# Transfers, banks and products reordered in a Transformer layer on eight cores

**Trace summary.** The page is one execution under the profiler, slowest core; times in us unless marked ns, Lnnn a source line. Parts: engine busy times, 40 slices in busy tenths (PEclk is TensorE's granted clock), DMA queues, the critical chain, the costliest instruction groups (busy, mean ns, idle before and its releaser), DMA issues.

```text
span 3248.1 us, 75959 instructions; the slowest of 8 cores (3223.6 to 3248.1 us)
## 1 busy us (share of the span) xinstructions
PE 2625.3 (81%) x29547; PEld 1044.7 (32%) x29620; DVE 888.3 (27%) x1172; ACT 2299.2 (71%) x2970; POOL 89.4 (3%) x111
## 2 busy tenths in 40 slices
PE   4667778768888888888888898888888887876888
PEld 2323333333332332333333233333333322222333
DVE  4344552671111111111121111111212110106654
ACT  2211112447999899899989989989998999992332
POOL 2000000000000000000000000000000030001110
PEclk9888889979999999999999999999999999998899
DMA  8645455105221222122122112112212231003111
GB/s 177 170 124 156 156 149 150 53 10 126 93 77 43 80 80 79 52 81 79 46 87 79 53 68 78 66 67 79 79 53 80 80 87 33 2 2 52 52 52 52
DMA packets 66362, 258.44 MB, mean 80 GB/s; under 512 B 8674, under 2 KB 25186, under 8 KB 47076
## 3 DMA queue, kind: packets, MB, share of 16 engines
q1 hardware_dynamic: 53060, 232.02, 21.1%
q0 software_dynamic: 12960, 21.57, 4.3%
HBM read 228.73 MB, written 46.40 MB: 85 GB/s over the span
## 4 chain that ended last, share of the span: by engine, by line
ACT 35%; PE 31%; issue 15%; DMA 8%; DVE 8%; ACTq 1%; SPq 1%; DVEq 0%
ACT PT L1021 34%; DMA XS<-x_all 7%; PE PS L733 7%; PE PS L751 5%; PE PS L783 3%; DVE MI L428 3%; PE PS L760 2%; PE PS L879 2%; DVE bst L319 2%; PE PS L846 2%; PE PS L615 2%; PE PS L896 2%; PE PS L659 2%; PE PS L904 2%; DVE ST L401 1%
## 5 line engine op out<-in xcount | busy, mean ns | idle before, releaser
L1021 ACT ACTIVATE PT<-PS 128x820 bf16<-128x820 f32 x2560 | 2009.1, 851 | 183.4 <-PE PS L733 145.5
L733 PE MATMUL PS<-QT,KT 64*128 64x410 bf16 x5120 | 868.6, 340 | 306.2 <-ACT PT L1021 298.0
L751 PE MATMUL PS<-PT,VP 128*32 128x410 bf16 x10240 | 681.1, 343 | 7.3 <-DVE MI L448 5.2
L733 PEld LDWEIGHTS PS<-QT,KT 64*128 64x128 bf16 x5120 | 282.7, 93 | 1051.4 <-issue 1043.8
L760 PE MATMUL PS<-PT,eg 128*1 128x410 bf16 x5120 | 442.3, 335 | 0.0
L478 DVE TENSOR_SCALAR KT<-PS,bias_s 128x512 bf16<-128x512 f32 x112 | 84.1, 751 | 957.0 <-PE PS L783 957.0
L615 PE MATMUL PS<-VP,XT 128*128 128x512 bf16 x1008 | 255.8, 415 | 99.3 <-DVE ST L401 60.0
L783 PE MATMUL PS<-XT,XS 128*32 128x512 bf16 x3584 | 271.1, 378 | 0.0
L751 PEld LDWEIGHTS PS<-PT,VP 128*32 128x32 bf16 x10240 | 155.3, 94 | 249.4 <-issue 249.4
L615 PEld LDWEIGHTS PS<-VP,XT 128*128 128x128 bf16 x1024 | 106.3, 105 | 246.5 <-issue 147.0
L448 DVE COPY MI<-PS 128x410 f32<-128x410 f32 x40 | 23.3, 583 | 521.7 <-PE PS L760 521.7
(11 more groups left out here) (103 smaller groups left out, 1430.3 us busy)
## 6 DMA issues: line engine op xcount, KB each, us to landing
XT<-xT_d SPq DMA_DIRECT2D x116, 1024.0 KB, 4.8
XS<-x_all SPq DMA_DIRECT2D x16, 2048.0 KB, 15.1
xT_d<-XT SPq DMA_DIRECT2D x16, 1024.0 KB, 10.1
vP_d<-ST SPq DMA_DIRECT2D x16, 1024.0 KB, 7.0
VP<-vP_d SPq DMA_DIRECT2D x8, 2048.0 KB, 7.8
XS<-x_all SPq DMA_DIRECT2D x16, 512.0 KB, 3.9
y<-XS SPq DMA_DIRECT2D x16, 512.0 KB, 2.6
vw_d<-PT SPq DMA_DIRECT2D x4, 1024.0 KB, 11.2
```

Source lines behind the costliest of these rows:

```text
L733: i = e.matmul(bank(2 * (n % 2) + h)[:, 0:CW], KT[r:r + 64, k0:k0 + 128], QT[r:r + 64, q0:q0 + CW], start=True, stop=True, tile_position=( ...
L751: e.matmul(bank(4)[32 * q:32 * q + 32, 0:CW], VP[:, v0:v0 + 32], PT[:, p0:p0 + CW], start=(j == 0), stop=(j == NJ - 1), tile_position=(0, ...
L1021: e.activation(out=PT[:, 2 * CW * slot:2 * CW * (slot + 1)].rearrange("p (h t) -> p h t", h=2), in_=bank(2 * (n % 2), 2).rearrange("p (h t ...
```

**Starting point.**

| | span us | TensorE busy us | VectorE busy us | ScalarE busy us | granted clock |
|---|---|---|---|---|---|
| whole | 3248.1 | 2625.3 | 888.3 | 2299.2 | 0.956 |
| sweep, 40 to 190 us | 150 | 98.55 | 58.94 | 40.75 | 0.84 |
| sweep, 190 to 470 us | 280 | 197.08 | 141.79 | 46.05 | 0.85 |
| end of the sweep, 470 to 520 us | 50 | 36.20 | 13.22 | 3.44 | 0.90 |
| local attention, 520 to 740 us | 220 | 161.41 | 130.52 | 91.17 | 0.85 |
| global attention, 1010 to 1280 us | 270 | 233.00 | 44.73 | 246.20 | 1.00 |
| last pair of heads, 2680 to 2930 us | 250 | 194.91 | 29.76 | 234.56 | 0.99 |
| FFN, 2930 to 3248 us | 318 | 253.58 | 178.82 | 100.60 | 0.89 |

**Reference program.**

```python
def attn(x):                       # x = layernorm(input), 2 x 8192 x 1024, 16 heads of 64
    v = x @ w_v + b_v
    wq, wk = split(x @ w_wqk + b_wqk)          # local attention, windows of 64 tokens
    wout = softmax(wq @ wk.T / 8 + w_bias) @ v_of_the_window
    q, k = split(x @ w_qk + b_qk)              # global attention over all 8192 tokens
    out = softmax(q @ k.T + g_bias) @ v        # g_bias: one number per key
    return (wout + out) @ w_out + b_out

def ffn(x):                        # x = layernorm(x1)
    prev = x shifted by one token, zeros first
    xr, xk = mu_r * x + (1 - mu_r) * prev, mu_k * x + (1 - mu_k) * prev
    return sigmoid(xr @ W_r.T) * (relu(xk @ W_k.T) ** 2 @ W_v.T)

x1 = input + attn(layernorm(input))
y = x1 + ffn(layernorm(x1))
```

**Modification.** In the sweep, the load of group G+3 and the store of the transposed group G+1 are issued ahead of the stores of group G's values, and the local values are staged in two buffers. In the local attention the scores use one pair of banks and the products two pairs by turns, where it was the other way round. In the global attention one product of the keys of the next pair (and one of its queries, for the first five groups) is made in each of the steps of a group of eight, in 16 of 20 such groups per pair; the reciprocal's sums move to another bank and VectorE's work at the end of a chunk is put in another order. In the FFN the transposes of the next group come after the second of four blocks of gate and value products, and the mixes of the next group after the third and the fourth.

```diff
...
-        vwst = PT[:, 0:4096].rearrange("p (b m) -> p b m", b=4)
+        vwst = [PT[:, 0:4096].rearrange("p (b m) -> p b m", b=4),
+                AO[:, 9216:13312].rearrange("p (b m) -> p b m", b=4)]
...
-        def unit_keys(p, k):
-            return (k - 4) // 2 if p < NP - 1 and 4 <= k < 36 and k % 2 == 0 else None
-
-        def unit_queries(p, k):
-            return (k - 5) // 2 if p < NP - 1 and 5 <= k < 15 and k % 2 == 1 else None
-
-        def keys_before(p, k):
-            return 16 * p + (min(max(k - 4, 0) + 1, 32) // 2 if p < NP - 1 else 0)
+        def unit_group(p, s):
+            return s - 2 if p < NP - 1 and 2 <= s < 18 else None
...
-            for G in range(NG):
+            def load_x(G):
+                e.wait_ge(s_nrm, 4 * (G - 2) + 4)
+                e.dma_start(out=xs[G % 2], in_=g["x_all"][512 * G:512 * (G + 1), :].rearrange(
+                    "(b p) m -> p b m", p=128)).then_inc(s_x[G % 2], 16)
+
+            def store_xT(G):
                 e.wait_ge(s_xe, 4 * G + 4)
                 e.dma_start(out=xT_d[G].rearrange("p (c t) -> p c t", c=8), in_=xT[G % 2]
                             ).then_inc(s_xst[G % 2], 16)
-                if G + 2 < NG:
-                    e.wait_ge(s_nrm, 4 * G + 4)
-                    e.dma_start(out=xs[G % 2],
-                                in_=g["x_all"][512 * (G + 2):512 * (G + 3), :].rearrange(
-                                    "(b p) m -> p b m", p=128)).then_inc(s_x[G % 2], 16)
+
+            load_x(2)
+            store_xT(0)
+            for G in range(NG):
+                if G + 3 < NG:
+                    load_x(G + 3)
+                if G + 1 < NG:
+                    store_xT(G + 1)
                 e.wait_ge(s_ve, 4 * G + 4)
                 e.dma_start(
                     out=vP_d.rearrange("c p (b m) -> p c b m", m=128)[:, :, 4 * G:4 * G + 4, :],
                     in_=vst[G % 2]).then_inc(s_vst[G % 2], 16)
                 if G < 5:
-                    e.wait_ge(s_vwe, 4 * G + 4 if G < 4 else 17)
-                    e.dma_start(out=vw_d[G].rearrange("p (b m) -> p b m", b=4)[:, 0:(4 if G < 4 else 1), :],
-                                in_=vwst[:, 0:(4 if G < 4 else 1), :]).then_inc(s_vwst, 16)
+                    nb = 4 if G < 4 else 1
+                    e.wait_ge(s_vwe, 4 * G + nb)
+                    e.dma_start(out=vw_d[G].rearrange("p (b m) -> p b m", b=4)[:, 0:nb, :],
+                                in_=vwst[G % 2][:, 0:nb, :]).then_inc(s_vwst[G % 2], 16)
 
             e.wait_ge(s_xst[0], 16 * 8)
...
+            e.wait_ge(s_vwst[1], 16 * 2)
...
-                e.reciprocal(out=recw[:, 0:cols], in_=bank(7)[:, 0:cols]).then_inc(s_wrc, 1)
+                e.reciprocal(out=recw[:, 0:cols], in_=bank(5 + 2 * (u % 2))[:, 0:cols]).then_inc(s_wrc, 1)
...
-                e.tensor_tensor(out=out, in0=bank(6)[:, 0:cols].rearrange("p (c t) -> p c t", c=c),
+                e.tensor_tensor(out=out, in0=bank(4 + 2 * (u % 2))[:, 0:cols].rearrange("p (c t) -> p c t", c=c),
...
+
+            def split_sums(it):
...
-                e.reciprocal(out=rec, in_=bank(6)[:, 0:CW]).then_inc(s_rec, 1)
+                e.reciprocal(out=rec, in_=bank(7)[:, 0:CW]).then_inc(s_rec, 1)
...
-            def unit_out(p, k):
-                G = unit_keys(p, k)
-                if G is not None:
...
+            def unit_out(p, s):
+                G = unit_group(p, s)
+                if G is None:
+                    return
+                e.wait_ge(s_uk, 16 * p + G + 1)
+                k0 = 8192 * ((p + 1) % 2) + 512 * G
+                e.tensor_scalar(out=KT[:, k0:k0 + 512], in0=bank(6),
+                                scalar1=b_k[:, p + 1:p + 2], scalar2=None, op0=AL.add
+                                ).then_inc(s_uke, 1)
+                if G < 5:
...
             for it in range(NP * NC):
-                for k in range(8):
-                    unit_out(it // NC, 8 * (it % NC) + k)
-                    if k == 0 and it > 0:
+                p, c = it // NC, it % NC
+                if it > 0:
+
+                    sums_out(it - 1)
+                    unit_out((it - 1) // NC, 4 * ((it - 1) % NC) + 3)
+                    split_sums(it - 1)
+                    if c != 1:
                         attention_end(it - 1)
-                sums_out(it)
+                for k in range(3):
+                    unit_out(p, 4 * c + k)
+                if c == 1:
+                    attention_end(it - 1)
+            sums_out(NP * NC - 1)
+            split_sums(NP * NC - 1)
             attention_end(NP * NC - 1)
...
                     e.wait_ge(s_rv, k + 1)
                     e.tensor_tensor(out=x1[k % 8], in0=x1[k % 8], in1=sg[k % 2], op=AL.add
                                     ).then_inc(s_y, 1)
-                    if G < 3:
-                        for cc in (2 * b, 2 * b + 1):
+                    if G < 3 and b >= 2:
+                        for cc in range(4 * b - 8, 4 * b - 4):
                             mix(16 + 16 * G + cc, G + 1, cc, False)
...
             def w_scores(u):
                 w, b, s = u // 8, (u // 2) % 4, u % 2
                 e.wait_ge(s_we, 16 * (w + 1))
-                if u >= 2:
-                    e.wait_ge(s_wex, u - 1)
-                if u < 2:
+                if u > 0:
+                    e.wait_ge(s_wex, u)
+                if u == 0:
...
-                            out = bank(2 + 2 * (u % 2) + h)[:, 128 * k:128 * (k + 1)]
+                            out = bank(2 + h)[:, 128 * k:128 * (k + 1)]
...
-                if u > 0:
-                    e.wait_ge(s_wno, u)
+                if u > 1:
+                    e.wait_ge(s_wno, u - 1)
...
-                            i = e.matmul(bank(6 + what)[64 * h:64 * h + 64, nq * k:nq * (k + 1)],
+                            i = e.matmul(bank(4 + 2 * (u % 2) + what)[64 * h:64 * h + 64, nq * k:nq * (k + 1)],
...
             def unit(st):
 
                 it, t = st // 32, st % 32
-                p, k, quarter = it // NC, 8 * (it % NC) + t // 4, t % 4
-                G = unit_keys(p, k)
...
+                p, k, c = it // NC, 4 * (it % NC) + t // 8, t % 8
+                G = unit_group(p, k)
+                if G is None:
+                    return
+                f = 16 * p + G
+                if c == 0:
+                    e.wait_ge(s_ux[f % 2], 16 * (f // 2 + 1))
+                    if f == 0:
+                        e.wait_ge(s_wk2, 128)
+                    else:
+                        e.wait_ge(s_uke, f)
+                for q in range(4):
+                    m = 128 * (p + 1) + 32 * q
+                    i = e.matmul(bank(6)[32 * q:32 * q + 32, :], w_k[:, c, m:m + 32],
+                                 xT[f % 2][:, c, :], start=(c == 0), stop=(c == 7),
+                                 tile_position=(0, 32 * q), skip_group_check=True)
+                if c == 7:
+                    i.then_inc(s_uk, 1)
...
+                if G < 5:
+                    tw = 512 if G < 4 else 2
+                    if c == 0:
                         if 5 * p + G == 0:
                             e.wait_ge(s_wq2, 128)
                         else:
                             e.wait_ge(s_uqe, 5 * p + G)
-                    for c in (2 * quarter, 2 * quarter + 1):
...
+                            e.wait_ge(s_rec, it if it % NC == 0 else NC * p)
+                    for q in range(4):
...
-            def denominators(it, units):
+            def denominators(it, queries):
                 e.wait_ge(s_lo, it + 1)
-                if units > 0:
-                    e.wait_ge(s_uke, units)
+                if queries > 0:
+                    e.wait_ge(s_uqe, queries)
                 if it > 0:
                     e.wait_ge(s_rec, it)
-                e.matmul(bank(6)[:, 0:CW], sel16[:, :], hi, start=True, stop=False)
-                e.matmul(bank(6)[:, 0:CW], sel16[:, :], lo, start=False, stop=True
+                e.matmul(bank(7)[:, 0:CW], sel16[:, :], hi, start=True, stop=False)
+                e.matmul(bank(7)[:, 0:CW], sel16[:, :], lo, start=False, stop=True
                          ).then_inc(s_bc, 1)
 
...
                     scores(2 * st + 3)
                 weighted(st)
                 unit(st)
-                if st % 32 == 5 and st >= 32:
-                    it = st // 32
-                    denominators(it - 1, keys_before(it // NC, 8 * (it % NC) + 1))
-            denominators(NP * NC - 1, 112)
+                it, c = st // 32, st // 32 % NC
+                if it > 0 and st % 32 == (25 if c == 1 else 4):
+
+                    denominators(it - 1, 5 * min(it // NC + (1 if c > 0 else 0), NP - 1))
+            denominators(NP * NC - 1, 35)
...
                 e.wait_ge(s_mx, 16 + 16 * G)
-                e.wait_ge(s_x1, min(4 * G + 9, 17))
                 e.wait_ge(s_ka, 8 * G + 8)
                 for b in range(4):
                     k = 4 * G + b
+                    if b < 2:
```

(48 more changed lines are left out.)

**Forecast.** Four stages, each with its own limit, the sweep's chain following loads of x: sweep -90, local attention -20, its start -5, attention -5, FFN -10, in sum -130 us, giving 3116 us, 8 times in 10 between 3065 and 3170.

**Effect.** Run time went down by 3.6%.

The changed kernel is faster: the ratio to the kernel before is 0.9642, with a 95% interval from 0.9605 to 0.9678, about 116 us of 3246.31 us.

A forecast was written before the change was run, and what follows sets the result against it.

The forecast's parts named there:

- The wait for the load: Sweep: loads of x, issued only after the previous group's values are stored, each take 13 us that nothing hides.
- The size of the sweep: Sweep: about 21 us per group late, about 25 instead of 34 us for the first five; -90 us after contention.
- Contention of transfers: Sweep: contention of loads and stores takes back some of 110 us, leaving -90 us.
- The second staging buffer of the local values: Sweep, first five groups: staging of local values gets a second buffer, part of going from 34 to about 25 us.
- The local attention and its start: Local attention: about 0.6 us for each of 33 units, -20 us; its start, tied to its weights, -5 us.
- The attention: Global attention: one product per step shortens a stall but doubles their number; -5 us, between -50 and +30.
- the boundary: Global attention, chunk boundaries: the key bank is now emptied behind two copies; counted within the attention's -5 us.
- The FFN: FFN: two blocks of products fill TensorE's standstill three times, but four mixes instead of two follow the last block; -10 us.
- The feared slower outcome: DMA limits the sweep; 896 attention steps stall 0.15 us more, costing 134 us: about 3270 us; slower by over 0.5%: 0.02.

**Why the prediction was right in direction and size, and which terms were off.**

The forecast was 3116 us, a gain of 130 us; the kernel took about 3131 us, a gain of about 116 us. The main cause of the measured gain is the order of transfers in the sweep: with these transfers reordered alone, above all the load of x issued one group earlier, the sweep went from 445.0 to 363.2 us between its first and last eviction of keys, and the kernel to 0.977 of its time. With everything else changed and the old order put back it took 3203 to 3206 us, and the sweep 437.7 us. Those are the slowest cores; on the median core the sweep went from 431.5 to 365.9 us by the new order alone. The errors of the terms cancel in part, which is luck: the sweep and the attention gave 10.5 and 6 us less than forecast, the FFN 7.5 us more.

- **The wait for the load: right.** The forecast said that the load of a group was issued after the stores of the group before, and wanted at once. In the trace before, VectorE waits 104.6 us for x in the sweep, 14 times; in the trace after, no such wait is listed for the sweep; with the old order put back it is 100.1 us. VectorE's waits before, 40 to 500 us:

```profile
DVE bst L319 <- DMA XS<-x_all: 104.6, 14, 11.5
```

In that trace the store of a group's values, the store of the next transposed group and the load are issued one right behind the other, at 273.95, 274.40 and 275.02 us, so it was the wait for the values that held the load. The Trainium skill, page "DMA: Bandwidth & Descriptors", section "Rules for kernel authors", says to issue a DMA early, compute, and wait on its semaphore late; the traces agree, as the wait for x is gone once the load is issued early. The earlier store of the transposed group, part of that order, wasn't tried by itself.
- **The size of the sweep: a step that was off.** The forecast took 21 us per group late in the sweep, 6 us less in ten groups, and 25 us for the first five, 9 us less; that is 105 us and not the 110 us it names, of which it kept 90 us. Measured are 24.0 us from one eviction of keys to the next late in the sweep, where it was 28.8 us on average (27 us is near the shortest), and 27.6 us over the first five, where it was 35.2 us; in all 79.5 us. The forecast took TensorE's busy time, 19.7 us, nearly as the length of a group. At 28.8 us a group that time was about 20.3 us, and it stayed at 20.39 us. On top of it TensorE waits for the next group's normalized tokens and for the copies of its transposes, 27.6 and 22.8 us over the sweep (5.0 and 27.0 us before, when it also waited 98.4 us among the values, nearly all of which is gone): that is the part the forecast left out. The waits of TensorE in the sweep of the kernel after:

```profile
PE PS L601 <- DVE XN L352: 27.6, 15, 2.4
PE PS L601 <- ACT XT L956: 22.8, 13, 2.6
```

- **Contention of transfers: wrong for the loads.** It was to take back some of the gain. The median time to landing of a load of x went from 15.1 to 14.1 us, although 165 instead of 145 GB/s were moved late in the sweep. The stores of transposed groups did get slower, 12.9 us for 10.1 us, but none of TensorE, VectorE and ScalarE is listed as waiting for them in the sweep. What the sweep lacked to the forecast is in the terms above. The loads among the issues of the kernel after (size, median us to landing):

```profile
XS<-x_all SPq DMA_DIRECT2D x16, 2048.0 KB, 14.1
```

- **The second staging buffer of the local values: no gain shown.** The forecast counted it for the first five groups. With the early loads the median core's sweep took 365.9 us with one buffer and 364.3 us with two, and with the late loads 431.5 and 431.0 us. On the slowest cores the differences are 2.3 us against the second buffer and 7.3 us for it, within the spread of the cores of one execution.
- **The local attention and its start: right in size.** Forecast were 25 us together, measured 23.5 us. On the slowest cores the stage took 249.2 and 253.1 us in the two kernels with one pair of banks for the products, and 225.7 to 226.4 us in the three with two pairs. Units went from 5.11 to 4.46 us while TensorE also projects (sixteen matmuls of projections alone take 3.56 us), and from 5.54 to 4.26 us at the end, where VectorE's reciprocal of 3.37 us and its product set the pace. The stage's start came 3.6 us nearer to the end of the values (13.1 us for 16.7 us). The forecast tied it to the weights; in both traces TensorE's wait there (13.23 us before, 9.67 us after) ends with the load of a stored transposed group.
- **The attention: the sum right, the boundary wrong.** The forecast expected one product per step to shorten a stall and double their number, with nearly nothing left; ScalarE's waits for scores went from 351 to 473, and the stage from 2188.4 to 2189.6 us. A product costs 0.11 us of step time with one or two per step, since it stands ahead of the next step's first score. With the product moved between the two scores, and the last eviction of a chunk moved as well, the stage took 2109.0 us with the same products, and steps with one product 1.59 us instead of 1.69 us. TensorE's program order was the cost there, not its work; steps with two products only went from 1.80 to 1.77 us, in a stretch where TensorE was busy for 53.79 of 55 us. The Trainium skill, page "PSUM — Partial Sum Buffer", section "Engine vs sequencer instructions", says that matmuls start and complete in program order; the trace agrees, with the first score starting 0.33 us behind the start of the product ahead of it. The extra stall feared at the boundary of a chunk isn't there: TensorE waited 3.4 us in all for evicted keys, and ScalarE stalls 0.66 us at a boundary with key products in both kernels.
- **The FFN: a term that was too small.** The forecast gave 10 us, the stage got 17.5 us shorter. The forecast had TensorE stand still from 3000.36 to 3008.11 us; by the trace it stood still for 5.48 us and then transposed from 3005.83 us on. Before, in the first group, TensorE ended the output projection at 3000.36 us and began the gate product at 3010.26 us, 9.9 us later with 3.8 us of transposes in it; in the next two groups these gaps are 10.7 and 11.2 us. After, it goes on at once, and the transposes cost it 3.2 us between two blocks, so the three groups gain 6.7, 7.5 and 8.0 us. The four mixes behind the last block lengthen the wait of the next product from 6.39 to 8.13 us, 1.7 us, and about as much in the other two groups, where the forecast's sum (three gaps of 7.75 us less 10 us) left room for about 4 us each. These two give 22.2 - 5.3 = 16.9 us. The rows of TensorE in order of time, before:

```profile
3005.83 1.87 PE L864 MATMUL PS<-id,XN 128*128 128x128 bf16 x16 [5.48 <-DVE XN L347]
...
3010.26 4.07 PE L896 MATMUL PS<-KT,ST 128*128 128x512 bf16 x15 [0.22 <-issue]
...
3044.89 1.44 PE L879 MATMUL PS<-ST,KT 128*128 128x512 bf16 x3 [6.39 <-DVE ST L528]
```

After, with the transposes (line 880) between two blocks:

```profile
2910.84 3.62 PE L923 MATMUL PS<-VP,QT 128*128 128x512 bf16 x16
2914.30 1.06 PE L880 MATMUL PS<-id,XN 128*128 128x128 bf16 x16
...
2917.53 3.62 PE L915 MATMUL PS<-KT,ST 128*128 128x512 bf16 x16
...
2939.64 2.72 PE L895 MATMUL PS<-ST,KT 128*128 128x512 bf16 x6 [8.13 <-DVE ST L545]
```

The feared slower outcome, a sweep limited by DMA and 0.15 us more per attention step, came in neither part. Its price doesn't add up either: with 134 us more in the attention, the 35 us that the local attention and the FFN were to give, and nothing won in the sweep, it is about 3345 us and not 3270 us. How the FFN's gain divides between the moved transposes and the moved mixes is read from the traces; it wasn't tried on the chip by itself.

**What to carry to other kernels.**

Where one program issues loads and stores, a load that stands behind a store inherits the store's wait, as here; look in the chain for loads that begin late although their buffer was free, and move them ahead by a whole stage. A group's time after that isn't the busy time of the next engine: add the handovers that remain between two groups. Filler work costs by its place, not only by its amount: put it where its engine waits for a bank, not ahead of the operation that the critical engine needs next. Hold a difference of a few us between the slowest cores of two kernels against the spread of all cores: here 7.3 us of a stage were nothing on the median core.

**What the runs showed of the hardware.**

Loads and stores that now ran side by side didn't slow the loads: 2 MB of x landed in a median of 14.1 us, and in 15.1 us before, with 165 and 145 GB/s moved late in the sweep. The 1 MB stores of transposed groups went from 10.1 to 12.9 us. TensorE's granted clock stayed at 0.85 in the sweep though its waits there shrank. Three stretches of one group of the kernel after (us, busy by engine, TensorE clock, DMA share, GB/s) show where it falls, transposes, keys and values in turn:

```profile
291.00:295.00 4.00, 2.46 (x27) 2.27 (x26) 2.69 (x4) 2.61 (x3) 0.00 (x0) 0.60 0.44 141
295.00:298.20 3.20, 3.20 (x9) 1.10 (x8) 0.00 (x0) 1.27 (x2) 0.00 (x0) 0.50 1.10 192
299.00:309.00 10.00, 10.00 (x48) 4.51 (x47) 6.60 (x12) 0.29 (x1) 0.00 (x0) 1.00 0.87 290
```

The keys of a group follow transposes, among which TensorE had waited 1.87 us for normalized tokens and 1.34 us for an emptied bank; they run at 0.50, the lower level (1.2 GHz), and the values behind them at 1.00. At the 0.22 us of the values the eight products would take 1.8 us instead of 3.41 us, so the fall costs the keys some 1.6 us per group, an estimate from these rows. It isn't a new cost, it moved. Before, the clock fell in the values, behind a wait of about 5 us for VectorE (0.63 in the 5.8 us that follow it), and the keys ran at 1.00:

```profile
379.04 5.72 PE L615 MATMUL PS<-VP,XT 128*128 128x512 bf16 x16 [5.07 <-DVE ST L401]
...
389.72 1.67 PE L601 MATMUL PS<-XT,KT 128*128 128x512 bf16 x7
```
